# A pairwise-interaction tower: dense layers in four column groups, two-row-group diagonal products, respaced fillers behind the pair sums

## The chip, the cores and the metric

The program runs on one core of one Trainium2 chip. The metric is the device time of one execution in microseconds (us). The engines are called by the names that the profile gives them: PE (TensorE) with its weight loads PEld, DVE (VectorE), ACT (ScalarE), POOL (GpSimd) and SP, whose queue starts most of the transfers.

## The reference

Forty embedding fields of width 32 are looked up for 2048 rows, every pair of fields gives one number per row through its own 32x32 matrix, and a three-layer network runs on the 780 numbers and 16 dense inputs:

```python
e = stack([tbl_f[ids[:, f]] for f in range(40)], axis=1)      # 2048 x 40 x 32
i, j = triu_indices(40, k=1)                                  # 780 pairs
z = einsum('bke,kef,bkf->bk', e[:, i, :], W, e[:, j, :])      # 2048 x 780
h = concatenate([z, dense_ctx], axis=1)                       # 2048 x 796
h = maximum(h @ W_top1 + b_top1, 0)                           # 512
h = maximum(h @ W_top2 + b_top2, 0)                           # 256
y = h @ W_top3                                                # 2048 x 1
```

## The kernel before, in words

**Tiling.** The 2048 rows are four chunks `s` of N = 512. The 40 fields are ten groups of four, so a group's embeddings, transposed, fill 128 partitions (`eT[:, group]`, 32 partitions for each field). A pair of groups (gs, gd) with gd <= gs is one *step* `j`; there are 55 (`STEPS`), in rows of gs: the last step of each row is the *diagonal* one (gs = gd), ten in all: 0, 2, 5, 9, 14, 20, 27, 35, 44, 54.

**One step** has three parts. `make` (PE, L419) multiplies each source field's 32 partitions with its 32x128 weights: four matmuls, each in its own 32 rows of the array, into two PSUM *units* of 1024 columns in `ring` (three units deep). `multiply` (DVE, L282) multiplies each unit elementwise with the other group's `eT` into `prod` (five deep). `reduce` (PE, L445) adds up 32 partitions at a time with a 128x32 selection matrix, four matmuls in four groups of 32 columns of the array, accumulated into `zbank`. A diagonal step has one unit: `OWN` says which field multiplies which. Its two halves are made from 32 rows (L424) and from 96 rows (L425), and its `reduce` is two matmuls. Every float32 matmul of the program is two instructions in the trace, so `make` shows as x8.

**The order on PE** is written out by hand. Iteration j of chunk s issues `make(j + 1)`, then transposes (`turn`, L403), then *fillers*, then `reduce(j)`:

```python
for j in range(NJ):
    make(s, j + 1)                 # waits until multiply has freed the ring slots
    ... turn                       # transposes a gathered group
    ... mlp(s - 1, t, k, misc)     # dense layers of the chunk before, L460
    ... look_up(s + 1, g, k)       # one-hot lookups of the next chunk, L394
    ... mlp(s, 0, k, misc)         # chunk 3 only: its own first tile, early
    reduce(s, j)                   # waits for multiply(s, j)
```

The dense layers are 128x128 weights on 512 columns: 28 matmuls in layer 1 (4 outputs `t` of KT = 7), 8 in layer 2, and 2 with a single output column in layer 3. The lookups are 24 a chunk for the twelve small tables, each twelve bf16 matmuls in four column groups. At which j each filler stands is told by `MLP_AT`, `LOOKUP_AT`, `TURN_AT` (ranges or single steps). All fillers write one PSUM bank, `misc`, that ACT empties.

**The other engines.** DVE also builds the one-hot matrix `hot` of each lookup (L272), after `multiply` of the steps that `HOT_AT` lists; the builds of chunk s + 1 are made in chunk s, from `idb`, the ids broadcast to all partitions. `idb` is one buffer. SP refills it (L208), and in SP's queue that transfer stands behind a wait for the end of a chunk:

```python
for s in range(1, NS):
    for g in range(OHG):
        sp.wait_ge(hot_ready, (s - 1) * OHSTEPS + sum(kts[:g + 1]))
        load_ids_broadcast(s, g)
    sp.wait_ge(reduced, s * NU)
    sp.dma_start(dense[:], ctxT[s])
```

So the ids of chunk 2 are loaded when chunk 0 has been summed, and those of chunk 3 when chunk 1 has. POOL gathers the rows of the large tables. Behind the last chunk there is a tail: the rest of its dense layers, L460 into `ring`.

Of the kernel before, what the change touches and what calls it, by code (L numbers as in the profile page):

```python
# [7 lines left out]
P = 128  # L8
B = 2048
F = 40  # L10
D = 32
NS = 4
N = B // NS
NT = N // P
GS = P // D
# [6 lines left out]
STEPS = [(gs, gd) for gs in range(NG) for gd in range(gs + 1)]  # L22
ROW = [g * (g + 1) // 2 for g in range(NG + 1)]

OWN = [(0, 2, 0), (0, 3, 0), (1, 0, 0), (2, 1, 0), (3, 1, 1), (3, 2, 1)]
NJ = len(STEPS)
KT = (NJ + SPT - 1) // SPT
UNITS = [2 if gs != gd else 1 for gs, gd in STEPS]
# [4 lines left out]
RING = 3  # L33
PR = 5
OR = 6
ZR = 10
TWICE = OHG + 1
DENSE = 16
SELW = D + (SPT - 1) * SLOT
# [6 lines left out]


FIRST_TURN_AT = {g: ROW[g] - 2 for g in range(OHG, NG)}
TURN_AT = {4: 7, 5: 12, 6: 18, 7: 25, 8: 31, 9: 42}
NEXT_TURN_AT = 52  # L50
MLP_AT = [(1, 7), (8, 12), (19, 25), (26, 31), (36, 39), (39, 42), (43, 45)]
LOOKUP_AT = [(14, 18), (32, 36), (46, 50)]
FIRST_LOOKUP_AT = [(14, 18), (36, 40), (46, 50)]
FIRST_HOT_AT = [2, 4, 6, 8, 10, 12, 15, 16, 18, 20, 22, 24, 26, 28, 37, 38, 39, 40, 41, 42, 43, 44, 47, 48]
HOT_AT = [2, 4, 6, 8, 10, 12, 15, 16, 18, 20, 22, 24, 26, 28, 33, 34, 35, 37, 39, 41, 43, 45, 47, 48]
EARLY_AT = 46


def turns_at(s, j):

    table = TURN_AT if s else FIRST_TURN_AT
    found = [(s, g) for g in table if table[g] == j]
    return found + ([(s + 1, OHG)] if j == NEXT_TURN_AT and s < NS - 1 else [])


def mlp_at(s, j):

    if not s:
        return []
    return [(t, k) for t, (a, b) in enumerate(MLP_AT) for k in range(MLP_K[t])  # L70
            if a + k * (b - a) // MLP_K[t] == j]


# [5 lines left out]
    return [(g, k) for g, (a, b) in enumerate(spread) for k in range(kts[g]) if a + k * (b - a) // kts[g] == j]  # L79


def early_at(s, j):

    return [j - EARLY_AT] if s == NS - 1 and 0 <= j - EARLY_AT < KT - 1 else []


def misc_order(kts):
# [25 lines left out]
def build(nc, vocab, ids_oh, ids_g, ctxT, w_pairs, w1, w2, vecs, consts, small, tables, scratch, out):  # L113
# [1 line left out]
    KTM = max(kts)  # L115
    OHSTEPS = sum(kts)
    assert all(v == kts[i // GS] * PV for i, v in enumerate(vocab[:OHG * GS]))
    assert len(HOT_AT) == OHSTEPS
    nth = misc_order(kts)
    filled = filled_order(nth)  # L120

    with ExitStack() as ctx:
# [24 lines left out]
        zt = sb("zt", [P, ZR, N], F32)  # L147
        h1 = sb("h1", [P, H1 // P, N], F32)
        h2 = sb("h2", [P, H2 // P, N], F32)
        yrow = sb("yrow", [1, N], F32)  # L150
        dense = sb("dense", [DENSE, N], F32)


# [100 lines left out]
        @block.vector  # L254
        def _(dve):
            def rest_of_tables(g):
                dve.wait_ge(part_hi, g + 1)
                nc.vector.tensor_tensor(rest(g), stage(g), tsplit[g][0:PV, 0], ALU.subtract).then_inc(part_rest, 1)  # L258

            def low_tables(g):  # L260
                dve.wait_ge(part_mid, g + 1)
                nc.vector.tensor_tensor(tsplit[g][0:PV, 2], rest(g), tsplit[g][0:PV, 1],
                                        ALU.subtract).then_inc(part_lo, 1)

            def build_hot(s, n):
                g = next(i for i in range(OHG) if n < sum(kts[:i + 1]))
                k = n - sum(kts[:g])
                if k == 0:
                    dve.wait_ge(idb_in[g], s * 16 + 16)
                if s * OHSTEPS + n >= OR:  # L270
                    dve.wait_ge(hot_used, s * OHSTEPS + n - OR + 1)
                nc.vector.tensor_scalar(hot[0:PV, (s * OHSTEPS + n) % OR], idb[0:PV, g], vcol[g][0:PV, k:k + 1],  # L272
                                        None, ALU.is_equal).then_inc(hot_ready, 1)

            def multiply(s, j):
                gs, gd = STEPS[j]
                for u in range(s * NU + UOFF[j], s * NU + UOFF[j + 1]):
                    dve.wait_ge(u_ready, u + 1)
                    if u >= PR:
                        dve.wait_ge(reduced, u - PR + 1)  # L280
                    e_d = eT[:, e_slot(s, gd):e_slot(s, gd) + 1, :].to_broadcast([P, 2, N])
                    nc.vector.tensor_tensor(prod[:, u % PR], ring[:, u % RING], e_d, ALU.mult).then_inc(multiplied, 1)  # L282

            dve.wait_ge(idraw_in, 16)
            nc.vector.tensor_copy(idhalf[:], idraw[:]).then_inc(idhalf_ready, 1)
            rest_of_tables(0)
            low_tables(0)
            dve.wait_ge(con_in, 16)
            for n in range(OHSTEPS):
                if n in (OR, OR + kts[0]):  # L290
                    rest_of_tables(1 + n // (OR + kts[0]))
                if n in (OR + 1, OR + kts[0] + 1):
                    low_tables(1 + n // (OR + kts[0]))
                build_hot(0, n)
            for s in range(NS):
                for j in range(NJ):
                    multiply(s, j)
                    for n in range(OHSTEPS):
                        if s < NS - 1 and (HOT_AT if s else FIRST_HOT_AT)[n] == j:
                            build_hot(s + 1, n)  # L300

        @block.scalar
        def _(act):
# [21 lines left out]
            def finish_mlp(s, t, src, done):  # L325
                if t < H1 // P:
                    nc.scalar.activation(h1[:, t], src, ACT.Relu, bias=b1c[:, t:t + 1]).then_inc(done, 1)  # L327
                elif t < NM - 1:
                    m = t - H1 // P
                    nc.scalar.activation(h2[:, m], src, ACT.Relu, bias=b2c[:, m:m + 1]).then_inc(done, 1)  # L330
                else:
                    if s:
                        act.wait_ge(y_stored, s * 16)
                    nc.scalar.activation(yrow[:], src[0:1], ACT.Copy).then_inc(done, 1)

            def load_small(g):
                act.dma_start(stage(g), small[g].rearrange("p (f k d) -> p f k d", f=GS, d=D)).then_inc(small_in[g], 16)
# [17 lines left out]
            for s in range(NS):  # L355
                if s:
                    take_z(s - 1, KT - 1)
                for j in range(NJ):
                    k = z_tile_done(j - 1) if j else None
                    if k is not None:  # L360
                        take_z(s, k)
                    for group in turns_at(s, j):
                        take_group(*group)
                    for t, k in mlp_at(s, j):
                        if k == MLP_K[t] - 1:
                            act.wait_ge(misc_full, filled["mlp", s - 1, t] + 1)
                            finish_mlp(s - 1, t, misc[:], misc_taken)
                            if t == NM - 1:
                                act.wait_ge(misc_taken, nth["mlp", s - 1, t] + 1)
                                act.dma_start(out[s - 1], yrow[:]).then_inc(y_stored, 16)  # L370
                    for g, k in lookups_at(s, j, kts):
                        if k == kts[g] - 1:
                            take_group(s + 1, g)
# [2 lines left out]
                act.wait_ge(last_ready, t + 1)  # L376
                finish_mlp(NS - 1, t, last_dst(t), last_taken)
            act.wait_ge(last_taken, NM)
            act.dma_start(out[NS - 1], yrow[:]).then_inc(y_stored, 16)
            act.wait_ge(y_stored, NS * 16)  # L380

        @block.tensor
        def _(pe):
# [22 lines left out]
            def make(s, j):  # L406
# [10 lines left out]
                if gs != gd:  # L417
                    for a in range(GS):
                        mm = nc.tensor.matmul(ring[:, (u + a // 2) % RING, a % 2], wres[a * D:(a + 1) * D, j],  # L419
                                              eT[a * D:(a + 1) * D, e], start=True, stop=True)  # L420
                        if a % 2:
                            mm.then_inc(u_ready, 1)
                else:
                    nc.tensor.matmul(ring[:, u % RING, 1], wres[3 * D:P, j], eT[3 * D:P, e], start=True, stop=True)  # L424
                    mm = nc.tensor.matmul(ring[:, u % RING, 0], wres[0:3 * D, j], eT[0:3 * D, e], start=True, stop=True)  # L425
                    mm.then_inc(u_ready, 1)

            def reduce(s, j):
# [21 lines left out]
            def mlp(s, t, k, dst):  # L450
# [4 lines left out]
                elif t < NM - 1:  # L455
                    m = t - H1 // P
                    w, x = w2s[:, k, m * P:(m + 1) * P], h1[:, k]
                else:
                    w, x, dst = w3c[:, k:k + 1], h2[:, k], dst[0:1]
                return nc.tensor.matmul(dst, w, x, start=(k == 0), stop=(k == MLP_K[t] - 1))  # L460

            pe.wait_ge(con_in, 16)
            for g in range(OHG):
# [3 lines left out]
            for s in range(NS):  # L467
# [4 lines left out]
                for j in range(NJ):  # L472
# [3 lines left out]
                        make(s + 1, 0)  # L476
                    for group in turns_at(s, j):
                        turn(*group)
                    for t, k in mlp_at(s, j):
                        if k == 0:  # L480
                            pe.wait_ge(misc_taken, nth["mlp", s - 1, t])
# [5 lines left out]
                    for k in early_at(s, j):  # L487
                        if k == 0:
                            pe.wait_ge(misc_taken, nth["mlp", s, 0])
                        mlp(s, 0, k, misc[:])  # L490
                    reduce(s, j)

            for t in range(NM):
                if t == H1 // P:
                    pe.wait_ge(last_taken, H1 // P)
                elif t == NM - 1:
                    pe.wait_ge(last_taken, NM - 1)
                for k in range(0 if t else KT - 1, MLP_K[t]):
                    mm = mlp(NS - 1, t, k, last_dst(t))
                mm.then_inc(last_ready, 1)  # L500


def field_order(vocab):
# [93 lines left out]
```

## Time and profile before

| | |
|---|---|
| median of 3 runs | 776.43 us (774.4 to 776.69) |
| profiled execution, its own time | 776.17 us |
| span of its trace | 774.4 us |
| mean granted TensorE clock | 0.998 |
| PE busy in the span | 730.0 us (94%) |
| DVE busy | 545.6 us (70%) |
| POOL busy | 440.4 us (57%) |
| ACT busy | 67.0 us (9%) |

The span is that of the program's instructions; the execution's own time is 1.8 us more. Busy times add up the stretches in which an engine had at least one instruction under way; PE's matmuls overlap, so that a single one shows a longer time than it adds.

### The profile page before, as it was taken

How to read it: one execution, taken by the hardware profiler on the slowest of the kernel's cores; microseconds unless marked ns; L12 is line 12 of the kernel's file. 1: busy time of each engine (PE TensorE's matmuls, PEld its weight loads, DVE VectorE, ACT ScalarE, POOL GpSimd, SP SyncE). 2: the span in 40 equal slices, each digit the busy share in tenths (PEclk: the TensorE clock that was granted, in tenths of full speed). 3: DMA queues.
4: the chain of work that ended last, by engine and by line, in shares of the span. 5: the costliest groups of instructions: out<-in, count | busy, mean ns of one | idle time of the engine just before them, and what ended most of it. 6: DMA issues, size and time to landing. Idle time of an engine off the chain costs nothing.

```text
span 774.4 us, 11291 instructions
## 1 busy us (share of the span) xinstructions
PE 730.0 (94%) x4800; PEld 208.6 (27%) x4800; DVE 545.6 (70%) x503; ACT 67.0 (9%) x103; POOL 440.4 (57%) x452
## 2 busy tenths in 40 slices
PE   0699998999999999999999999999999999999998
PEld 0232222222222322322222322222322222222233
DVE  1868889898676777778667777777856676776710
ACT  2200000000000000010000000001000000001011
POOL 6777777777777777777777777777770000000000
PEclk9999999999999999999999999999999999999999
DMA  6950000000220000000050000000000000000000
GB/s 166 302 149 14 14 14 14 14 13 14 65 45 14 14 14 14 14 14 14 14 98 14 14 15 14 14 14 14 15 14 2 1 1 1 0 1 1 1 1 0
DMA packets 23696, 22.58 MB, mean 29 GB/s; under 512 B 7971, under 2 KB 22051, under 8 KB 23518
## 3 DMA queue, kind: packets, MB, share of 16 engines
q1 hardware_dynamic: 8768, 12.71, 6.4%
q0 software_dynamic: 14336, 7.37, 5.8%
q10 hardware_dynamic: 542, 1.77, 0.6%
q8 instruction: 38, 0.62, 0.3%
q14 instruction: 12, 0.10, 0.0%
HBM read 21.77 MB, written 0.06 MB: 28 GB/s over the span
## 4 chain that ended last, share of the span: by engine, by line
PE 87%; DVE 8%; DMA 3%; issue 2%; ACT 1%; DVEq 0%
PE ring L419 24%; PE zbank L445 23%; PE misc L460 15%; PE misc L394 8%; DVE prod L282 6%; PE ring L425 5%; PE ring L424 5%; PE ring L460 3%; PE misc L403 2%; DVE hot L272 1%; DMA scratch<-idhalf 1%; DMA idb<-scratch 1%; PE zbank L440 1%; DMA idraw<-ids_oh 0%; DVE zt L258 0%
## 5 line engine op out<-in xcount | busy, mean ns | idle before, releaser
L282 DVE TENSOR_TENSOR prod<-ring,eT 128x1024 f32<-128x1024 f32 x400 | 472.9, 1220 | 172.6 <-PE ring L419 124.1
L248 POOL DMA_INDIRECT enat<-table,idx x448 | 440.2, 982 | 139.5 <-issue 136.2
L445 PE MATMUL zbank<-prod,con 128*32 128x512 f32 x1600 | 237.6, 602 | 0.5 <-DVE prod L282 0.2
L419 PE MATMUL ring<-eT,wres 32*128 32x512 f32 x1440 | 205.3, 640 | 13.5 <-DVE prod L282 13.5
L419 PEld LDWEIGHTS ring<-eT,wres 32*128 32x128 f32 x1440 | 56.2, 182 | 167.0 <-DVE prod L282 110.0
L394 PE MATMUL misc<-hot,tsplit 125*32 125x512 bf16 x1152 | 72.9, 393 | 25.9 <-DVE hot L272 24.4
L460 PE MATMUL misc<-zt,w1s 128*128 128x512 f32 x182 | 95.3, 624 | 0.7 <-ACT zt L323 0.7
L272 DVE TENSOR_SCALAR hot<-idb,con 125x2048 bf16<-125x2048 f16 x96 | 72.6, 772 | 10.0 <-DMA idb<-scratch 10.0
L445 PEld LDWEIGHTS zbank<-prod,con 128*32 128x32 f32 x1600 | 38.5, 108 | 131.9 <-issue 71.5
L394 PEld LDWEIGHTS misc<-hot,tsplit 125*32 125x32 bf16 x1152 | 28.5, 99 | 79.4 <-issue 41.2
L460 PEld LDWEIGHTS misc<-zt,w1s 128*128 128x128 f32 x182 | 30.0, 188 | 59.8 <-issue 56.0
L425 PE MATMUL ring<-eT,wres 96*128 96x512 f32 x80 | 45.0, 645 | 0.0
L424 PE MATMUL ring<-eT,wres 32*128 32x512 f32 x80 | 44.8, 640 | 0.0
L313 ACT ACTIVATE eT<-misc 128x512 f32<-128x512 f32 x40 | 23.9, 598 | 202.3 <-PE misc L403 117.2
L323 ACT ACTIVATE zt<-zbank 128x512 f32<-128x512 f32 x28 | 16.7, 597 | 218.4 <-PE zbank L445 218.4
L460 PE MATMUL misc<-h,w2s 128*128 128x512 f32 x48 | 25.4, 631 | 0.0
L327 ACT ACTIVATE h<-misc,vec 128x512 f32<-128x512 f32 x13 | 9.0, 689 | 166.1 <-PE misc L460 166.1
L424 PEld LDWEIGHTS ring<-eT,wres 32*128 32x128 f32 x80 | 11.7, 182 | 33.1 <-DVE prod L282 17.6
L425 PEld LDWEIGHTS ring<-eT,wres 96*128 96x128 f32 x80 | 11.9, 188 | 30.3 <-issue 30.3
L460 PE MATMUL ring<-zt,w1s 128*128 128x512 f32 x42 | 18.2, 592 | 0.0
L403 PE MATMUL misc<-con,enat 128*128 128x128 f32 x112 | 18.0, 283 | 0.0
L403 PEld LDWEIGHTS misc<-con,enat 128*128 128x128 f32 x112 | 12.3, 141 | 19.6 <-issue 19.6
(25 smaller groups left out, 65.0 us busy)
## 6 DMA issues: line engine op xcount, KB each, us to landing
enat<-table,idx POOLq DMA_INDIRECT x448, 2.3
idb<-scratch SPq DMA_DIRECT2D x12, 512.0 KB, 10.6
w1s<-w SPq DMA_DIRECT2D x1, 1792.0 KB, 14.6
prod<-small ACTq DMA_DIRECT2D x3, 500.0 KB
wres<-w_pairs SPq DMA_DIRECT2D x1, 640.0 KB, 12.0
wres<-w_pairs SPq DMA_DIRECT2D x1, 576.0 KB, 10.8
wres<-w_pairs SPq DMA_DIRECT2D x1, 512.0 KB, 11.5
w2s<-w SPq DMA_DIRECT2D x1, 512.0 KB, 15.5
```

The lines of the kernel that those rows point to most:

```text
L248: pool.indirect_dma_start(out=enat[:, g - OHG, t, f * D:(f + 1) * D], out_offset=None, in_=tables[g * GS + f], in_offset=bass.IndirectOffs ...
L272: nc.vector.tensor_scalar(hot[0:PV, (s * OHSTEPS + n) % OR], idb[0:PV, g], vcol[g][0:PV, k:k + 1], None, ALU.is_equal).then_inc(hot_ready, 1)
L282: nc.vector.tensor_tensor(prod[:, u % PR], ring[:, u % RING], e_d, ALU.mult).then_inc(multiplied, 1)
L313: nc.scalar.activation(eT[:, e_slot(s, g)], misc[:], ACT.Copy).then_inc(misc_taken, 1)
L323: nc.scalar.activation(zt[:, (s * KT + k) % ZR], zbank[:], ACT.Copy).then_inc(z_taken, 1)
L394: mm = nc.tensor.matmul(misc[f * D:(f + 1) * D], tsplit[g][0:PV, part, f, k], hot[0:PV, n % OR, f], start=(k == 0 and part == 0), stop=(k ...
L403: mm = nc.tensor.transpose(misc[:, t * P:(t + 1) * P], enat[:, g - OHG, t], ident)
L419: mm = nc.tensor.matmul(ring[:, (u + a // 2) % RING, a % 2], wres[a * D:(a + 1) * D, j], eT[a * D:(a + 1) * D, e], start=True, stop=True)
L424: nc.tensor.matmul(ring[:, u % RING, 1], wres[3 * D:P, j], eT[3 * D:P, e], start=True, stop=True)
L425: mm = nc.tensor.matmul(ring[:, u % RING, 0], wres[0:3 * D, j], eT[0:3 * D, e], start=True, stop=True)
L445: mm = nc.tensor.matmul(zbank[a * D:(a + 1) * D], pick, prod[:, (u + a // 2) % PR, a % 2], start=fresh, stop=last, skip_group_check=True)
L460: return nc.tensor.matmul(dst, w, x, start=(k == 0), stop=(k == MLP_K[t] - 1))
```

## The change

1. `mlp` issues each matmul of layers 1 and 2 as four, of 32 output columns each, into the four 32-partition parts of the same output. Layer 3 becomes four matmuls of 128 rows of the batch, each into the first partition of one part, and `yrow` becomes 128x128.
2. The two halves of a diagonal `make` are 64 rows each; `OWN` is laid out for it.
3. `reduce(s, j)` stands ahead of the dense-layer and lookup fillers of the iteration.
4. The fillers are spaced otherwise, with tables of their own for the last chunk; the one-hot builds are spaced by a formula, `hots_at`, in place of `HOT_AT`; `ZR` is 12.
5. In the tail, layer 2 starts before the last output of layer 1 is taken, and layer 3 before the last of layer 2.

```diff
-OWN = [(0, 2, 0), (0, 3, 0), (1, 0, 0), (2, 1, 0), (3, 1, 1), (3, 2, 1)]
+OWN = [(1, 0, 0), (0, 2, 0), (1, 3, 0), (3, 0, 1), (2, 1, 1), (3, 2, 1)]
+HALF = P // 2
-ZR = 10
+ZR = 12
-TURN_AT = {4: 7, 5: 12, 6: 18, 7: 25, 8: 31, 9: 42}
-NEXT_TURN_AT = 52
-MLP_AT = [(1, 7), (8, 12), (19, 25), (26, 31), (36, 39), (39, 42), (43, 45)]
-LOOKUP_AT = [(14, 18), (32, 36), (46, 50)]
+TURN_AT = {4: 7, 5: 13, 6: 19, 7: 26, 8: 34, 9: 42}
+LAST_TURN_AT = {4: 7, 5: 13, 6: 19, 7: 26, 8: 34, 9: 39}
+NEXT_TURN_AT = 53
+MLP_AT = [(1, 7), (14, 19), (20, 26), (35, 42), (43, 46), (46, 49), (49, 51)]
+LAST_MLP_AT = [(1, 7), (8, 13), (14, 19), (20, 26), (27, 30), (30, 34), (36, 38)]
+LOOKUP_AT = [(8, 13), (27, 34), (50, 53)]
 FIRST_LOOKUP_AT = [(14, 18), (36, 40), (46, 50)]
-FIRST_HOT_AT = [2, 4, 6, 8, 10, 12, 15, 16, 18, 20, 22, 24, 26, 28, 37, 38, 39, 40, 41, 42, 43, 44, 47, 48]
-HOT_AT = [2, 4, 6, 8, 10, 12, 15, 16, 18, 20, 22, 24, 26, 28, 33, 34, 35, 37, 39, 41, 43, 45, 47, 48]
-EARLY_AT = 46
+EARLY_AT = [40, 42, 44, 46, 48, 50]
...
+def hots_at(s, kts):
+    used = [j for j in range(NJ) for _ in lookups_at(s, j, kts)]
+    return [min(used[n], max(used[n - OR] + 1 if n >= OR else 0, n * NJ // len(used))) for n in range(len(used))]
...
-                    nc.tensor.matmul(ring[:, u % RING, 1], wres[3 * D:P, j], eT[3 * D:P, e], start=True, stop=True)
-                    mm = nc.tensor.matmul(ring[:, u % RING, 0], wres[0:3 * D, j], eT[0:3 * D, e], start=True, stop=True)
+                    for h in range(2):
+                        mm = nc.tensor.matmul(ring[:, u % RING, h], wres[h * HALF:(h + 1) * HALF, j],
+                                              eT[h * HALF:(h + 1) * HALF, e], start=True, stop=True)
...
-                    w, x, dst = w3c[:, k:k + 1], h2[:, k], dst[0:1]
-                return nc.tensor.matmul(dst, w, x, start=(k == 0), stop=(k == MLP_K[t] - 1))
+                    for a in range(GS):
+                        mm = nc.tensor.matmul(dst[a * D:a * D + 1, 0:P], w3c[:, k:k + 1], h2[:, k, a * P:(a + 1) * P],
+                                              start=(k == 0), stop=(k == MLP_K[t] - 1))
+                    return mm
+                for a in range(GS):
+                    mm = nc.tensor.matmul(dst[a * D:(a + 1) * D], w[:, a * D:(a + 1) * D], x,
+                                          start=(k == 0), stop=(k == MLP_K[t] - 1))
+                return mm
...
                     for group in turns_at(s, j):
                         turn(*group)
+                    reduce(s, j)
                     for t, k in mlp_at(s, j):
...
-                    reduce(s, j)
...
+            pe.wait_ge(last_taken, H1 // P - 1)
+            for t in range(H1 // P, NM - 1):
+                for k in range(H1 // P - 1):
+                    mlp(NS - 1, t, k, last_dst(t))
+            pe.wait_ge(last_taken, H1 // P)
+            for t in range(H1 // P, NM - 1):
+                mlp(NS - 1, t, H1 // P - 1, last_dst(t)).then_inc(last_ready, 1)
+            for k in range(H2 // P):
+                pe.wait_ge(last_taken, H1 // P + k + 1)
+                mm = mlp(NS - 1, NM - 1, k, last_dst(NM - 1))
+            mm.then_inc(last_ready, 1)
```

## Rows read from the trace of the kernel before

**Rows 1.** Time by stretch: start and chunks 0 to 3, then the tail.

```profile
core 0: us, PE busy (x) PEld busy (x) DVE busy (x) ACT busy (x) POOL busy (x), PEclk, DMA share, GB/s
0.00:45.56 45.56, 19.64 (x289) 8.74 (x289) 23.75 (x31) 8.71 (x9) 32.58 (x36) 0.96 0.87 242
45.56:204.61 159.05, 148.96 (x1136) 40.81 (x1132) 134.67 (x125) 10.76 (x18) 121.87 (x123) 1.00 0.10 18
204.61:387.00 182.39, 181.45 (x1203) 51.46 (x1201) 135.04 (x124) 14.88 (x24) 138.80 (x144) 1.00 0.11 23
387.00:569.38 182.38, 181.44 (x1203) 51.45 (x1201) 135.11 (x124) 14.87 (x24) 138.80 (x144) 1.00 0.13 23
569.38:743.60 174.22, 171.46 (x921) 45.31 (x920) 117.06 (x99) 13.08 (x21) 8.31 (x9) 1.00 0.01 2
743.60:774.40 30.80, 27.02 (x62) 10.83 (x61) 0.00 (x0) 4.71 (x7) 0.00 (x0) 1.00 0.00 1
```

**Rows 2.** Chain that ended last, 410 to 436 us: start us, us, what.

```profile
415.13 1.72 PE misc L460 x4
416.85 0.99 PE zbank L445 x8
417.84 1.07 PE ring L419 x8
418.91 1.91 PE misc L460 x4
...
425.79 1.07 PE ring L419 x8
426.86 1.06 PE misc L460 x2
427.92 1.00 PE zbank L445 x8
428.91 1.07 PE ring L419 x8
429.98 0.59 PE misc L403 x4
430.57 1.00 PE zbank L445 x8
431.56 1.05 PE ring L424 x2
432.62 1.06 PE ring L425 x2
```

**Rows 3.** The same chain, 314 to 330 us: lookups.

```profile
316.58 1.41 PE misc L394 x24
317.99 0.86 PE zbank L445 x8
```

**Rows 4.** The same chain, 62 to 67 us, in chunk 0.

```profile
65.37 1.23 DVE prod L282
66.59 0.04 issue
66.64 1.14 PE ring L419 x8
```

**Rows 5.** Timeline of DVE, 62 to 70 us: start us, us, instructions.

```profile
62.43 2.36 DVE L282 TENSOR_TENSOR prod<-ring,eT 128x1024 f32<-128x1024 f32 x2 [1.28 <-PE ring L419]
64.71 0.74 DVE L272 TENSOR_SCALAR hot<-idb,con 125x2048 bf16<-125x2048 f16 x1
65.37 4.80 DVE L282 TENSOR_TENSOR prod<-ring,eT 128x1024 f32<-128x1024 f32 x4
```

**Rows 6.** Timelines, 200 to 222 and 386 to 397 us: SP and the first builds.

```profile
204.72 0.34 SPq L236 DMA_DIRECT2D dense<-ctxT  x1
205.11 1.53 SPq L208 DMA_DIRECT2D idb<-scratch  x3
...
210.72 0.88 DVE L272 TENSOR_SCALAR hot<-idb,con 125x2048 bf16<-125x2048 f16 x1 [0.61 <-DMA idb<-scratch]
...
394.93 0.84 DVE L272 TENSOR_SCALAR hot<-idb,con 125x2048 bf16<-125x2048 f16 x1 [2.44 <-DMA idb<-scratch]
```

**Rows 7.** Time by stretch around the one fall of the clock.

```profile
34.00:38.40 4.40, 2.25 (x36) 0.55 (x28) 3.94 (x6) 1.37 (x2) 3.48 (x4) 1.00 1.05 397
38.40:41.80 3.40, 3.02 (x32) 1.35 (x36) 3.40 (x7) 0.29 (x1) 2.49 (x4) 0.50 0.98 381
```

**Rows 8.** Timeline of the tail.

```profile
762.39 7.13 PE L460 MATMUL ring<-h,w2s 128*128 128x512 f32 x16 [0.78 <-ACT h L327]
...
770.30 1.88 PE L460 MATMUL ring<-h,vec 128*1 128x512 f32 x4 [0.78 <-ACT h L330]
...
772.22 0.59 ACT L334 ACTIVATE yrow<-ring 1x512 f32<-1x512 f32 x1 [1.97 <-PE ring L460]
```

**Rows 9.** Groups of instructions by line and shape: weight loads.

```profile
L445 PEld LDWEIGHTS zbank<-prod,con 128*32 128x32 f32 x1600 | 38.5, 108 | 131.9 <-issue 71.5 <-DVE prod L282 46.6 <-ACT zt L323 6.4
```

More of the change, by code:

```diff
@@ L48 @@
 FIRST_TURN_AT = {g: ROW[g] - 2 for g in range(OHG, NG)}
-TURN_AT = {4: 7, 5: 12, 6: 18, 7: 25, 8: 31, 9: 42}
-NEXT_TURN_AT = 52
-MLP_AT = [(1, 7), (8, 12), (19, 25), (26, 31), (36, 39), (39, 42), (43, 45)]
-LOOKUP_AT = [(14, 18), (32, 36), (46, 50)]
+TURN_AT = {4: 7, 5: 13, 6: 19, 7: 26, 8: 34, 9: 42}
[4 more added lines that the diff above has]
+LOOKUP_AT = [(8, 13), (27, 34), (50, 53)]
 FIRST_LOOKUP_AT = [(14, 18), (36, 40), (46, 50)]
-FIRST_HOT_AT = [2, 4, 6, 8, 10, 12, 15, 16, 18, 20, 22, 24, 26, 28, 37, 38, 39, 40, 41, 42, 43, 44, 47, 48]
-HOT_AT = [2, 4, 6, 8, 10, 12, 15, 16, 18, 20, 22, 24, 26, 28, 33, 34, 35, 37, 39, 41, 43, 45, 47, 48]
-EARLY_AT = 46
+EARLY_AT = [40, 42, 44, 46, 48, 50]
 def turns_at(s, j):
-    table = TURN_AT if s else FIRST_TURN_AT
+    table = FIRST_TURN_AT if s == 0 else LAST_TURN_AT if s == NS - 1 else TURN_AT
     found = [(s, g) for g in table if table[g] == j]
@@ L69, in mlp_at @@
         return []
-    return [(t, k) for t, (a, b) in enumerate(MLP_AT) for k in range(MLP_K[t])
+    spread = LAST_MLP_AT if s == NS - 1 else MLP_AT
+    return [(t, k) for t, (a, b) in enumerate(spread) for k in range(MLP_K[t])
             if a + k * (b - a) // MLP_K[t] == j]
@@ L79, in lookups_at @@
     return [(g, k) for g, (a, b) in enumerate(spread) for k in range(kts[g]) if a + k * (b - a) // kts[g] == j]
+def hots_at(s, kts):
+    used = [j for j in range(NJ) for _ in lookups_at(s, j, kts)]
+    return [min(used[n], max(used[n - OR] + 1 if n >= OR else 0, n * NJ // len(used))) for n in range(len(used))]
 def early_at(s, j):
-    return [j - EARLY_AT] if s == NS - 1 and 0 <= j - EARLY_AT < KT - 1 else []
+    return [k for k in range(KT - 1) if s == NS - 1 and EARLY_AT[k] == j]
 def misc_order(kts):
@@ L117, in build @@
     assert all(v == kts[i // GS] * PV for i, v in enumerate(vocab[:OHG * GS]))
-    assert len(HOT_AT) == OHSTEPS
     nth = misc_order(kts)
@@ L149, in build @@
         h2 = sb("h2", [P, H2 // P, N], F32)
-        yrow = sb("yrow", [1, N], F32)
+        yrow = sb("yrow", [P, P], F32)
         dense = sb("dense", [DENSE, N], F32)
@@ L295, in _ @@
             for s in range(NS):
+                hot_steps = hots_at(s, kts)
                 for j in range(NJ):
                     multiply(s, j)
-                    for n in range(OHSTEPS):
-                        if s < NS - 1 and (HOT_AT if s else FIRST_HOT_AT)[n] == j:
+                    for n, at in enumerate(hot_steps):
+                        if at == j:
                             build_hot(s + 1, n)
@@ L333, in finish_mlp @@
                         act.wait_ge(y_stored, s * 16)
-                    nc.scalar.activation(yrow[:], src[0:1], ACT.Copy).then_inc(done, 1)
+                    nc.scalar.activation(yrow[:], src[:, 0:P], ACT.Copy).then_inc(done, 1)
             def load_small(g):
@@ L369, in _ @@
                                 act.wait_ge(misc_taken, nth["mlp", s - 1, t] + 1)
-                                act.dma_start(out[s - 1], yrow[:]).then_inc(y_stored, 16)
+                                act.dma_start(out[s - 1], yrow[0:P:D]).then_inc(y_stored, 16)
                     for g, k in lookups_at(s, j, kts):
@@ L378, in _ @@
             act.wait_ge(last_taken, NM)
-            act.dma_start(out[NS - 1], yrow[:]).then_inc(y_stored, 16)
+            act.dma_start(out[NS - 1], yrow[0:P:D]).then_inc(y_stored, 16)
             act.wait_ge(y_stored, NS * 16)
@@ L490, in _ @@
                         mlp(s, 0, k, misc[:])
-                    reduce(s, j)
[L493 to L498, printed above, removed]
+            for t in range(H1 // P):
+                for k in range(0 if t else KT - 1, KT):
                     mm = mlp(NS - 1, t, k, last_dst(t))
                 mm.then_inc(last_ready, 1)
+            pe.wait_ge(last_taken, H1 // P - 1)
[9 more added lines that the diff above has]
+            mm.then_inc(last_ready, 1)
 def field_order(vocab):
@@ L590 @@
     scratch = nc.dram_tensor("scratch", (noh * B,), F16, kind="Internal").ap()
-    out = nc.dram_tensor("y", (NS, 1, N), F32, kind="ExternalOutput").ap()
+    out = nc.dram_tensor("y", (NS, GS, P), F32, kind="ExternalOutput").ap()
     build(nc, vocab, ap["ids_oh"], ap["ids_g"], ap["ctxT"], ap["w_pairs"], ap["w1"], ap["w2"], ap["vecs"],
```

## The prediction, on record before the changed kernel ran

> **What bounds the kernel now.** I read the time by stretch first, with the stretches cut where the first off-diagonal product of a chunk starts [rows 1]. In chunks 1 and 2 PE is busy 181.4 of 182.4 us and DVE 135: these chunks are PE's. In chunk 0 PE is busy 149 of 159 us and DVE 134.7: nobody is full, the two hand units to and fro. Chunk 3 is PE's again (171.5 of 174.2), and the tail of 30.8 us has PE alone. The clock is at full speed in all of them. POOL's gathers end in chunk 3's first microseconds and nobody waits for them.
>
> Then the chain that ended last, which in the PE-bound chunks is simply a list of PE's work, with prices [rows 2]. A product of an off-diagonal step adds 1.07 us, its pair sum 1.00, a transposed group 0.59. A filler matmul of the dense layers adds 0.86 (half of 1.72, where it follows the 96-row half), but the first after an off-diagonal product 1.06, and two 1.91: 0.20 more for the change from 32-row to full weights. A diagonal product is 1.05 + 1.06, its two halves one after the other. Two lookups add 1.41, and the pair sum behind them only 0.86 [rows 3]: both are in four column groups, so the pair sum's 0.14 of entry is gone. One lookup after the entry is thus 0.64.
>
> In chunk 0 most steps are bare. A product starts 0.04 us after the first of two units is multiplied and gives its own units about 1.17 later [rows 4]; with 1.23 for the multiply a bare step takes 2.45, whatever PE could do. DVE's own need is less: two units take 2.36 with the last one's full length, so they follow each other by 1.14, 2.28 a step; a one-hot build delays the next unit by 0.66 [rows 5].
>
> **The change part by part.** *Diagonal products.* No row shows a 64-row product. If its halves run side by side, as the four 32-row ones do, it takes the 1.07 of those; if not, the 2.11 of today's two halves [rows 2]. I take 1.07, since both 32-row and 32-column tiles of this kernel run side by side. It saves 1.04 in each of ten steps a chunk where PE binds. The Trainium skill, "TensorEngine Tiling (Array Packing)", Available Configurations, lists 64x128 as two independent tiles; by it the sum is the lower one.
>
> *Fillers in column groups, behind the pair sum.* The pair sum has just entered this mode, so a filler adds 0.86 each and the 0.20 of entry goes. In column groups, two float32 rounds plus entry take 1.00 in the pair sum, and two lookups keep the pace of their columns for six rounds [rows 2, 3]; so four 32-column matmuls should cost what one full one does. The cost from above: each round needs four 32-column loads of 108 ns [rows 9], eight a filler, 0.86 us if all of them stood open. I take zero. The Trainium skill, "TensorE: Matmul & The Clock Gate", Part 3, says that a weight load overlaps running matmuls only where the row group differs; column groups share all rows, so by it every filler would be dear. The lookups' 1.41 for 24 matmuls speaks against it.
>
> *Layer 3* becomes 128 columns instead of 512: two matmuls from 1.72 to a quarter, 0.43.
>
> *The pair sum ahead of the filler* loses cover: it needs both units of step j, ready 1.17 + 1.14 + 1.23 + 0.04 = 3.58 after step j's product started. Where the step before took 2.9 (one filler), that lies under the next product. It shows only after a bare step, and once where the diagonal product of step 2 follows the bare first iteration (0.4 a chunk). Builds are hidden with one filler: 2.28 + 0.66 = 2.94 against 2.93.
>
> *Chunks 1 and 2*, each: 55 products 58.9, 55 pair sums 55.0, 7 transposes 4.1, dense rows 1.0, 36 fillers 31.0, layer 3 0.4, 24 lookups of 0.64 15.4: 165.7 us. Waits: 0.4 (above); 0.2 for the layer-3 step (one short filler against 2.45); 0.3 where builds meet steps with one lookup (2.94 against 2.71); 0.5 at iteration 50, where a lookup wants `misc` right behind layer 3, past an ACT copy. 167.1 against 182.4.
>
> *The ids.* This is the part that speaks against the change. `hots_at` puts the first build of each chunk at step 0; it was at step 2. That build needs `idb`, and SP refills it only when the chunk before has been summed: the transfers are issued 0.5 us into chunk 1, and the first lands 6.1 us in (210.72 less 204.61); in chunk 2 7.9 us in (394.93 less 387.00) [rows 1, 6]. Today DVE comes to that build after step 2 and waits 0.61 and 2.44 in time it has to spare. Now it comes there before the chunk's first product is even ready, and queued behind it are the multiplies of step 1, then PE's pair sum of step 1, and behind that, since the order is turned, the fillers that would have covered it. The pair sum starts at 6.1 + 0.7 for the build + 2.36 = 9.2 us instead of 3.6: 5.6 us lost in chunk 1; 11.1 instead of 3.6, 7.5 us, in chunk 2. Chunk 0's ids come early, and chunk 3 builds none. PE has no later slack to win it back.
>
> PE then stands still 6 and 8 us. The one fall of the clock in this trace, to 1.2 GHz for 3.4 us, follows a stretch in which PE worked 2.25 of 4.4 us [rows 7]. So each stall probably brings one more; half of 3.4 is 1.7 us, 3.4 for two. Bounds: nothing if the low clock lies inside the stall, 6.8 if it lasts twice as long.
>
> *Chunk 0* as differences: seven iterations with diagonal product and transposes go from 2.11 + 0.44 + 0.99 = 3.54 (0.44 since today the transposes need no entry there) to 1.07 + 0.59 + 1.00 = 2.66: -6.2. The first two iterations give -1.2, the product that ends the chunk -1.0, the turn moved from iteration 52 to 53 -1.0. Builds come on worse places: the long diagonals that hid some are shorter, +1.2. Lookup steps are unchanged (1.07 + 1.00 + 1.28 against 3.34). Sum -8.2, 151 us; with doubt about the hand-overs 149 to 153.
>
> *Chunk 3*: 54 products 57.8, 55 pair sums 55.0, 6 transposes 3.5, dense rows 1.0, 42 fillers 36.1, layer 3 0.4, the last `zt` copy and filler 1.7: 155.5. Spreading the early fillers leaves seven bare steps (0.38 each), two nearly bare (0.16), and 1.2 in pair sums that wait behind them: 4.2. 159.7 against 174.2.
>
> *Tail*, 30.8 us: the first wait of 0.78 is covered by six layer-2 matmuls, layer 3's 1.88 becomes 0.4 and is half covered, two weight entries of 0.1, and ACT's last copy has 128 columns for 512 (no row; 0 to 0.5, I take 0.25) [rows 8]. 28.1.
>
> *Sum of the span*: 45.6 + 151.0 + 167.1 + 5.6 + 167.1 + 7.5 + 159.7 + 28.1 + 3.4 = 735.1 us, against 774.4. The profiled execution's own time is 1.8 more than its span and 0.3 under the median, so 736.9; I say 736.5.
>
> **The rivals.** *Halves in series.* The 64-row products run one after the other, at today's 2.11: 40 times 1.04 less some cover, about +39: 775 us, no change. For it: today's two halves do so. Against: they have different row sizes, and equal tiles run side by side. 0.07.
>
> *Open weight loads* (the slower side). 144 fillers (108, 6 early, 30 in the tail), each with eight loads of 108 ns: 0.86 x 144 = +124, some 860 us. It decides from 0.28 us a filler on, where the 40 us gained are used up. For it: eight instructions more per filler and the same rows in every group. Against: lookups and pair sums. 0.05.
>
> *No stall at the ids.* Either the transfer lands sooner or DVE's wait is covered after all: 736.5 less 13.1 and 3.4, 720 us. Against: the landings are in the trace, and nothing in the order lets DVE pass a build. 0.08.
>
> **How the numbers follow.** My forecast has 0.80. Its own range is the terms' bounds: clock 0 to 6.8, chunk 0 +-2, waits of turned pair sums +-2 a chunk, landings +-2: 728 to 746. Taking in the third case, 719 to 747; the first two stay out (0.12). A change under 0.3% (2.3 us) can't be told from none. Faster: the forecast, the third case and 0.02 of the first, whose cover may leave a few us, 0.90; within 0.3%: 0.04 of the first; slower: its last 0.01 and the second, 0.06.
>
> **What would show it.** In the trace after: diagonal products (line `ring<-eT`) 1.07 in the chain, two units side by side; fillers as x8 adding 0.86, with no gap to the pair sum; DVE waiting for `idb` some 6.7 us at the start of chunk 1 and 8.5 in chunk 2, and a pair sum of PE starting 9 and 11 us into them; a half clock just behind; chunks of 151, 173, 175 and 160 us, and a tail of 28. The prediction is wrong if chunks 1 and 2 show no such wait, or if a filler adds over 1 us.

## The result and the profile after

The changed kernel takes 735.4 us (median of 4 runs, 732.97 to 736.64) against 775.41 (4 runs): a ratio of 0.948, 95% interval 0.9447 to 0.9514. 736.5 was forecast. The profiled execution took 736.64, its span is 734.8, against 735.1 summed.

Time by stretch, cut at the same places as [rows 1]; the columns are those of [rows 1]:

```profile
0.00:46.86 46.86, 22.23 (x288) 9.45 (x288) 24.06 (x31) 8.71 (x9) 33.49 (x36) 0.93 0.80 242
46.86:197.21 150.35, 139.11 (x1136) 37.77 (x1132) 134.01 (x125) 10.65 (x18) 115.00 (x117) 1.00 0.09 17
197.21:372.25 175.04, 168.00 (x1430) 46.79 (x1428) 132.69 (x124) 14.56 (x24) 133.60 (x137) 0.98 0.14 23
372.25:546.85 174.60, 167.50 (x1431) 46.74 (x1429) 132.86 (x124) 14.55 (x24) 133.47 (x136) 0.98 0.13 23
546.85:706.40 159.55, 155.78 (x1194) 39.78 (x1196) 116.82 (x99) 12.77 (x21) 26.45 (x28) 1.00 0.02 4
```

| stretch | before | forecast | after |
|---|---|---|---|
| start | 45.6 | 45.6 | 46.9 |
| chunk 0 | 159.0 | 151.0 | 150.3 |
| chunk 1, with its wait and clock | 182.4 | 174.4 | 175.0 |
| chunk 2, with its wait and clock | 182.4 | 176.3 | 174.6 |
| chunk 3 | 174.2 | 159.7 | 159.6 |
| tail (to the span's end) | 30.8 | 28.1 | 28.4 |

In both traces the stretch of chunk 0 starts one product earlier than the other chunks, with the diagonal product of step 0. The start is 1.3 us longer than before, and nothing in the traces puts that down to the change: its clock is at 1.2 GHz for 6.8 us (37.3 to 44.1) where before it was for 3.4 [rows 7]. In the seven experiments below whose clock does not fall there, the start takes 43.2 to 44.6 us.

PE is busy 7 us less than the length of chunks 1 and 2, where before it was busy to within 1. The chain that ended last shows the new prices, 436 to 452 us:

```profile
437.35 0.86 PE misc L476 x8
438.21 1.06 PE ring L435 x4
439.27 0.59 PE misc L413 x4
439.85 0.99 PE zbank L456 x8
440.85 1.07 PE ring L429 x8
...
445.69 1.00 PE zbank L456 x8
446.69 0.86 PE misc L476 x8
```

(L429 is the product of an off-diagonal step, L435 the diagonal product, L456 the pair sum, L476 the dense-layer fillers, L413 a transpose, L281 a one-hot build and L291 the multiply.) The diagonal product is one piece of 1.06 where [rows 2] had 1.05 + 1.06. A filler behind the pair sum adds 0.86, without entry. The timeline at the start of chunk 1 shows what the forecast held against the change:

```profile
197.71 1.53 SPq L217 DMA_DIRECT2D idb<-scratch  x3
...
199.27 1.13 PE L435 MATMUL ring<-eT,wres 64*128 64x512 f32 x4
203.87 0.75 DVE L281 TENSOR_SCALAR hot<-idb,con 125x2048 bf16<-125x2048 f16 x1 [7.29 <-DMA idb<-scratch]
204.54 3.48 DVE L291 TENSOR_TENSOR prod<-ring,eT 128x1024 f32<-128x1024 f32 x3
206.94 0.20 PEld L456 LDWEIGHTS zbank<-prod,con 128*32 128x32 f32 x8 [7.37 <-DVE prod L291]
206.94 1.94 PE L456 MATMUL zbank<-prod,con 128*32 128x512 f32 x8 [6.54 <-DVE prod L291]
...
208.65 3.24 PE L476 MATMUL misc<-zt,w1s 128*32 128x512 f32 x16
```

DVE waits 7.29 us for the ids, PE 6.54 for DVE. Then the pair sum and the fillers take about twice their time: its 1.94 is a 1.07 at full speed. The granted clock says why:

```profile
199.27:204.50 5.23, 1.13 (x6) 0.30 (x4) 0.63 (x1) 0.00 (x0) 3.94 (x5) 1.00 1.00 147
204.50:211.40 6.90, 4.46 (x24) 0.99 (x24) 4.18 (x5) 0.00 (x0) 5.38 (x6) 0.51 0.80 127
374.31:378.60 4.29, 1.12 (x6) 0.29 (x4) 0.00 (x0) 0.00 (x0) 3.17 (x4) 1.00 0.98 141
378.60:385.40 6.80, 3.36 (x16) 0.79 (x20) 4.90 (x5) 0.00 (x0) 5.28 (x6) 0.50 0.91 155
```

It is at 1.2 GHz for 6.8 us in each of the two chunks, after PE has worked 1.1 of 5.2 us in chunk 1 and 1.1 of 4.3 in chunk 2. Iteration 1, from the diagonal product of step 2 to the next product, thus lasts 12.55 us in chunk 1 (199.27 to 211.82) and 12.10 in chunk 2, against 4.25 in chunk 3, which builds nothing.

### The profile page after: what moved, and what is told of

The parts are those of the page before. It is cut to its first block, busy times and chain, and to the rows that moved or that the text cites. A ratio compares the mean times of both kernels' runs of the same rounds, so it can differ in the third digit from the quotient of the medians.

```text
span 734.8 us, 13113 instructions
## 1 busy us (share of the span) xinstructions
PE 678.2 (92%) x5712; PEld 188.0 (26%) x5712; DVE 540.4 (74%) x503; ACT 65.7 (9%) x103; POOL 442.0 (60%) x452
## 4 chain that ended last, share of the span: by engine, by line
PE 83%; DVE 9%; DMA 4%; issue 2%; ACT 1%; SPq 0%; DVEq 0%
PE zbank L456 25%; PE ring L429 25%; PE misc L476 14%; PE misc L404 8%; DVE prod L291 7%; PE ring L435 5%; PE ring L476 3%; DMA idb<-scratch 3%; PE misc L413 2%; DVE hot L281 2%; DMA scratch<-idhalf 1%; PE zbank L451 1%; DMA idraw<-ids_oh 0%; DVE zt L267 0%; ACT tsplit L353 0%
## 5 line engine op out<-in xcount | busy, mean ns | idle before, releaser
L291 DVE TENSOR_TENSOR prod<-ring,eT 128x1024 f32<-128x1024 f32 x400 | 471.2, 1218 | 128.7 <-PE ring L429 107.8
L456 PE MATMUL zbank<-prod,con 128*32 128x512 f32 x1600 | 235.6, 609 | 15.5 <-DVE prod L291 15.2
L429 PE MATMUL ring<-eT,wres 32*128 32x512 f32 x1440 | 205.3, 640 | 12.1 <-DVE prod L291 11.7
L476 PE MATMUL misc<-zt,w1s 128*32 128x512 f32 x728 | 107.9, 606 | 0.7 <-ACT zt L333 0.7
L404 PE MATMUL misc<-hot,tsplit 125*32 125x512 bf16 x1152 | 80.8, 403 | 25.4 <-DVE hot L281 23.9
L429 PEld LDWEIGHTS ring<-eT,wres 32*128 32x128 f32 x1440 | 56.2, 182 | 148.5 <-DVE prod L291 111.2
L281 DVE TENSOR_SCALAR hot<-idb,con 125x2048 bf16<-125x2048 f16 x96 | 71.1, 760 | 21.8 <-DMA idb<-scratch 21.3
L456 PEld LDWEIGHTS zbank<-prod,con 128*32 128x32 f32 x1600 | 34.2, 108 | 168.8 <-DVE prod L291 99.3
L435 PE MATMUL ring<-eT,wres 64*128 64x512 f32 x160 | 45.2, 641 | 0.0
L476 PEld LDWEIGHTS misc<-zt,w1s 128*32 128x32 f32 x728 | 26.0, 112 | 58.2 <-issue 56.6
L476 PE MATMUL misc<-h,w2s 128*32 128x512 f32 x192 | 26.6, 593 | 0.0
L435 PEld LDWEIGHTS ring<-eT,wres 64*128 64x128 f32 x160 | 12.0, 184 | 30.6 <-DVE prod L291 14.3
L413 PE MATMUL misc<-con,enat 128*128 128x128 f32 x112 | 18.4, 286 | 0.0
L476 PE MATMUL ring<-zt,w1s 128*32 128x512 f32 x168 | 18.2, 592 | 0.0
L413 PEld LDWEIGHTS misc<-con,enat 128*128 128x128 f32 x112 | 11.7, 141 | 21.2 <-ACT h L337 9.1
L476 PEld LDWEIGHTS misc<-h,w2s 128*32 128x32 f32 x192 | 6.6, 110 | 14.4 <-issue 14.4
L476 PEld LDWEIGHTS ring<-zt,w1s 128*32 128x32 f32 x168 | 5.5, 110 | 12.6 <-issue 12.6
## 6 DMA issues: line engine op xcount, KB each, us to landing
wres<-w_pairs SPq DMA_DIRECT2D x1, 640.0 KB, 12.2
```

The lines of the kernel that those rows point to most:

```text
L404: mm = nc.tensor.matmul(misc[f * D:(f + 1) * D], tsplit[g][0:PV, part, f, k], hot[0:PV, n % OR, f], start=(k == 0 and part == 0), stop=(k ...
L413: mm = nc.tensor.transpose(misc[:, t * P:(t + 1) * P], enat[:, g - OHG, t], ident)
L435: mm = nc.tensor.matmul(ring[:, u % RING, h], wres[h * HALF:(h + 1) * HALF, j], eT[h * HALF:(h + 1) * HALF, e], start=True, stop=True)
L456: mm = nc.tensor.matmul(zbank[a * D:(a + 1) * D], pick, prod[:, (u + a // 2) % PR, a % 2], start=fresh, stop=last, skip_group_check=True)
L476: mm = nc.tensor.matmul(dst[a * D:(a + 1) * D], w[:, a * D:(a + 1) * D], x, start=(k == 0), stop=(k == MLP_K[t] - 1))
```

## The experiments

Each ran five times beside the kernel before; their ratios stand in the last table.

**Builds later.** In `hots_at`:

```diff
-max(used[n - OR] + 1 if n >= OR else 0, ...)
+max(used[n - OR] + 1 if n >= OR else 2, ...)
```

> The changed kernel with its first two one-hot builds of each chunk at step 2 instead of 0 and 2; nothing else. Theory (the wait for the ids, with the clock that falls in it, costs 8 us in each of chunks 1 and 2): the builds wait in time that DVE has to spare, the first iterations of chunks 1 and 2 take the 4.25 us of chunk 3 instead of 12.55 and 12.10, no half clock there, 719 us (735.4 less 16.2). Rival (something else is late there, PE's products or the dense layers' tile): the stretch stays above 8 us, over 727 us.

Measured: 718.24 us. The timeline at the start of chunk 1:

```profile
196.60 1.13 PE L435 MATMUL ring<-eT,wres 64*128 64x512 f32 x4
...
198.13 1.07 PE L456 MATMUL zbank<-prod,con 128*32 128x512 f32 x8 [0.40 <-DVE prod L291]
...
201.32 1.41 DVE L281 TENSOR_SCALAR hot<-idb,con 125x2048 bf16<-125x2048 f16 x2 [2.11 <-DMA idb<-scratch]
```

DVE still waits 2.11 us for the ids, but with three units multiplied, and the next product comes at 200.84: iteration 1 takes 4.24, in chunk 2 as well, and the clock stays full. Of the 18.6 us between the profiled spans, 2.3 are the start of the execution (44.55 for 46.86, not of this edit) and 0.35 chunk 0, whose builds also move. Chunks 1 and 2 give 8.1 and 7.9, 16.0 together, where the prediction had put 16.5 on wait and clock (13.1 + 3.4). The two chunks now take 166.96 and 166.72 us, for the 167.1 that it summed without them. The rival falls.

**Ids ahead in SP's queue.**

```diff
-            for s in range(1, NS):
-                for g in range(OHG):
+            for s in range(1, NS + 1):
+                for g in range(OHG if s < NS else 0):
...
-                sp.wait_ge(reduced, s * NU)
-                sp.dma_start(dense[:], ctxT[s]).then_inc(dense_in, 16)
+                if s > 1:
+                    sp.wait_ge(reduced, (s - 1) * NU)
+                    sp.dma_start(dense[:], ctxT[s - 1]).then_inc(dense_in, 16)
```

> The changed kernel with SP's queue reordered: the ids of chunk s + 1 are asked for when the builds that read the old ones are done, ahead of the wait for the end of chunk s - 1; the builds stay at step 0. Theory: the ids land in the middle of the chunk before, the wait is gone, 719 us as with the later builds, within 1.5. Rival (the build at step 0 costs by its place, also without a wait): 2 us or more above the kernel with later builds.

Measured: 718.47 us, the same as with later builds; chunks 1 and 2 take 166.73 us each. (In the kernels with the ids ahead, the line numbers are one higher than in the changed one.) The queue's timeline has the ids of chunk 2 asked for from 87.81 us on; before, they were behind the end of chunk 0:

```profile
87.81 92.01 SPq L217 DMA_DIRECT2D idb<-scratch  x3
194.12 0.34 SPq L246 DMA_DIRECT2D dense<-ctxT  x1
```

So the build at step 0 costs nothing in these chunks by its place; what it waited for stood behind a wait that it had no need of.

**The pair sum behind the fillers again.** `reduce(s, j)` moved back to the end of the iteration, all else as changed.

> The changed kernel with the pair sum back behind the fillers; all else as changed. Theory (column groups alone save the entry, the order saves nothing and uncovers waits): a filler step stays 2.92 (1.07 + 1.00 + 0.86), two fillers of 0.86 cover part of each wait for the ids, bare steps lose less: 731 us. Rival (the pair sum must come first for fillers to be cheap): 0.14 to 0.20 more in some 100 filler steps, 750 us.

Measured: 730.12 us. The chain, 264 to 276 us:

```profile
268.00 1.07 PE ring L429 x8
269.07 1.00 PE misc L476 x8
270.06 0.86 PE zbank L456 x8
```

The filler now pays the entry (1.00) and the pair sum none (0.86): 2.93 in either order. The entry is paid once for the two, since both are in column groups. Of the 5.7 us between the spans, 3.0 are the start. In iteration 1 of chunk 1 two fillers cover part of the wait, 9.06 for 12.55, but the half clock now lies over the product of iteration 2 too, 4.42 for 2.91: 2.0 us gained. Iterations 11, 12, 32 and 33 take 1.4 us more, and the chunk gains only 0.9 (174.13 for 175.04). The median met the expected number, but partly by the start; the two experiments with the ids ahead and another order, below, take the rest apart.

**PE kept busy.** Ahead of the pair sum of step 1, in chunks 1 and 2:

```diff
+                    if j == 1 and s in (1, 2):
+                        pe.wait_ge(misc_taken, nth["mlp", s - 1, 0])
+                        for _ in range(6):
+                            for a in range(GS):
+                                nc.tensor.matmul(misc[a * D:(a + 1) * D], w1s[:, 0, a * D:(a + 1) * D],
+                                                 zt[:, ((s - 1) * KT) % ZR], start=True, stop=True)
```

> The changed kernel with six dense-layer products computed into misc and thrown away (5.1 us of PE work at full clock) ahead of the pair sum of step 1 in chunks 1 and 2; the result is unchanged. It keeps PE busy while it would wait for the ids. Theory (2.2 us of each 8 is the half clock, not the wait): no half clock there, 4.4 us less, 731 us. Rival (the wait is all, the half clock lies inside it): 735 or a little more.

Measured: 729.66 us. By stretch, from the diagonal product on in chunk 1:

```profile
197.40:204.50 7.10, 6.45 (x54) 1.76 (x52) 2.44 (x3) 0.00 (x0) 5.50 (x6) 1.00 0.93 155
204.50:208.50 4.00, 3.36 (x32) 0.99 (x32) 2.38 (x3) 0.00 (x0) 3.09 (x4) 1.00 0.82 140
```

The same wait, with discarded work in it, and no half clock. Iteration 1 takes 10.42 and 10.28 us instead of 12.55 and 12.10. So the half clock cost 2.1 and 1.8 us, 3.9 of the 16.2; the wait proper is 6.2 and 6.0. Of the 5.8 us between the spans 1.6 are the start, and 4.2 remain, for 4.4 expected.

**The diagonal products alone**, on the kernel before: `OWN`, `HALF` and the two 64-row halves of the diff, nothing else.

> The kernel before with only the diagonal products as two halves of 64 rows (with its OWN). Theory: 1.04 less in each of 39 diagonal iterations, some of it covered in chunk 0: 735 us, as much as the whole change. Rival (the gain of the whole change is shared evenly with the fillers and their spacing): 755 us.

Measured: 738.24 us, 36.5 less than the 774.72 beside it. Chunks of 149.8, 173.0 and 173.0 us. The expected 735 was 3 us too low. In chunk 1 it is 9.4 less, not 10.4, because five iterations in which a dense-layer filler (L462 here) follows the diagonal product, 1, 4, 8, 19 and 26, give 0.85 and not 1.05. The chain in iteration 1:

```profile
196.74 1.06 PE ring L426 x4
197.80 1.91 PE misc L462 x4
199.71 1.00 PE zbank L447 x8
```

Behind the 96-row half two fillers took 1.72 [rows 2]; behind the 64-row product they take 1.91. The 0.20 of entry, which the fillers did not pay there before, comes back. In the whole change it doesn't, since the pair sum stands between.

**The column groups alone**, on the kernel before: `mlp` and `yrow` of the diff, with the pair sum last and the old spacing.

> The kernel before with only the dense layers in column groups, the pair sum still behind the fillers, layer 3 as in the change. Theory (entry saved without the order): 75 filler iterations behind 32-row products lose 0.20 each, 15 us; layer 3 four times 1.3 and its ACT copy, 5 to 6: 754 us. Rival (the order is needed): only layer 3, 769 us.

Measured: 757.16 us, 17.6 less. A pair of fillers behind a 32-row product, 226 to 240 us:

```profile
232.33 1.07 PE ring L419 x8
233.40 1.85 PE misc L464 x16
235.26 0.85 PE zbank L445 x4
```

1.85 + 0.85 for 1.91 + 0.98 in the kernel before. It needs no new order. The expected 754 was 3 us too low, and most of that is layer 3: iterations 43 to 45 take 8.67 us against 9.29, 0.6 a chunk for the 1.3 reckoned, since two of the three now take the 2.45 or 2.92 that DVE allows them; the tail gains 1.0.

**Ids ahead and the pair sum last together.**

> The changed kernel with both the ids ahead in SP's queue and the pair sum behind the fillers. Theory: the 718.5 of the first, less what the sum ahead of the fillers uncovers apart from the ids, 0.4 in chunk 3 and 0.05 to 0.2 behind bare steps: 717 us. Rival (the order matters only through the ids): 718.5.

Measured: 716.82 us, but not for the reason given. Between the profiled spans are only 0.5 us (715.0 for 715.5 with the ids ahead alone): the start gives 0.2, chunks 0 and 3 give 1.3, and chunks 1 and 2 take 1.1 back. Chunks 1 and 2 are longer than with the ids ahead alone (167.3 against 166.7 each), although iteration 1 falls from 4.24 to 3.77. Iterations 11, 12, 32 and 33 rise from 3.36, 2.74, 2.72, 2.72 to 3.84, 2.92, 3.18, 2.92. In the chain, iteration 11:

```profile
227.09 0.75 DVE hot L282
227.84 2.26 DVE prod L292 x2
230.10 0.67 DVE hot L282
230.77 0.04 issue
230.81 0.83 PE misc L405 x12
231.65 0.86 PE zbank L457 x8
```

There `hots_at` builds a one-hot in the step whose lookup reads it. With the lookup ahead of the pair sum, PE waits for the build (230.10 + 0.67, and the lookup follows); with the sum ahead, the sum covers the build. Nor is the order a matter of the ids alone, as the rival had it.

**The old spacing.** The changed kernel with the tables of before.

> The changed kernel with the tables of before (turns, dense layers, lookups, builds, early ones at 46 to 51); the builds then start at step 2. To compare with the changed kernel whose builds start at step 2 (718.2). Theory (even spacing is worth only the bare steps it fills, three of 0.38 in each of chunks 1 and 2, less a 0.5 hand-over each): 1 to 2 us more, 720. Rival (even spacing carries the gain): over 725 us.

Measured: 719.12 us, 0.9 above the changed kernel with builds from step 2, less than two medians of this kernel can tell apart. Chunks 1 and 2 are longer by 0.8 and 1.0 (167.76 each against 166.96 and 166.72), which is what the bare steps less the hand-over were to be worth. Even spacing carries about 2 us. As the change was made, with its first build at step 0, the new tables cost 16 us more than the old ones (735.4 against 719.12).

**The pair sum between.** Dense fillers ahead of it, lookups behind it, the ids ahead in SP's queue.

```diff
                     for k in early_at(s, j):
                         ...
+                    reduce(s, j)
                     for g, k in lookups_at(s, j, kts):
                         look_up(s + 1, g, k)
```

> The changed kernel with the ids ahead in SP's queue and the pair sum between: dense-layer fillers ahead of it, lookups behind it. Theory (a dense filler covers the pair sum's wait for DVE; a lookup whose build stands in the same step is covered by the pair sum): iteration 1 takes 3.77 as with the sum last, iterations 11, 12, 32 and 33 take 3.36, 2.74, 2.72, 2.72 as with the sum first; spans of chunks 1 and 2 of 166.3 us against 166.7 and 167.3, in all 716 us. Rival (the two orders differ by something else, a mode change for instance): no iteration shorter than the better of the two orders, and some longer.

Measured: 714.32 us. Iteration 1 takes 3.77, the four iterations 3.36, 2.74, 2.72, 2.72, and chunks 1 and 2 165.6 us each, shorter than in either order. Iterations 10 to 12:

```profile
225.49 0.65 PE misc L405 x12
226.14 1.07 PE ring L430 x8
227.22 1.00 PE zbank L457 x8
228.21 1.30 PE misc L405 x24
```

These save 0.5 us a chunk against the ids ahead alone, as expected. Another 0.7 was not expected and belongs to neither side of the theory: iteration 50, where a lookup waits for ACT to take layer 3 out of `misc`, falls from 4.87 to 4.20, under the 4.78 of the order with the sum last. With the ids ahead alone the chain runs over ACT:

```profile
343.97 1.05 PE zbank L457 x8
345.02 0.26 PE misc L473 x8
...
345.31 0.29 ACT yrow L345
...
345.64 2.12 PE misc L405 x36
```

With the pair sum between layer 3 (L473) and the lookups (L405), the sum covers ACT's copy:

```profile
343.08 0.33 PE misc L473 x8
343.41 0.86 PE zbank L457 x8
344.27 1.95 PE misc L405 x36
```

The two make 1.1 us a chunk, 165.6 for 166.7; chunk 3 gives 0.8.

| kernel | median us | ratio to before, 95% |
|---|---|---|
| changed | 735.4 | 0.948 (0.9447 to 0.9514) |
| builds from step 2 | 718.24 | 0.9261 (0.9242 to 0.928) |
| ids ahead | 718.47 | 0.9265 (0.9246 to 0.9284) |
| sum behind fillers | 730.12 | 0.9422 (0.94 to 0.9444) |
| PE kept busy | 729.66 | 0.9414 (0.9392 to 0.9435) |
| diagonal alone | 738.24 | 0.9525 (0.9511 to 0.9539) |
| columns alone | 757.16 | 0.9774 (0.9758 to 0.9791) |
| ids ahead, sum last | 716.82 | 0.9253 (0.9238 to 0.9267) |
| old spacing, builds from 2 | 719.12 | 0.9286 (0.9271 to 0.9302) |
| ids ahead, sum between | 714.32 | 0.9219 (0.9202 to 0.9236) |

## Why the prediction was right

The mechanism and the sum held; that the sum came within 0.3 us of the span is in part luck. The stretches missed by +1.3 (start), -0.7 (chunk 0), +0.6 (chunk 1), -1.7 (chunk 2), -0.1 (chunk 3) and +0.3 (tail), and these cancel. The start, for one, was taken over from the trace before and came out longer by a fall of the clock that the forecast did not contain.

- *Diagonal products in parallel*: 1.06 in the chain, against 1.07 taken, and 36.5 us by themselves. With the 17.6 of the column groups alone that is 54.1, of the 56.3 that the change gains with builds from step 2. The halves in series, 2.11, fall.
- *Column groups*: 0.86 a filler, loads hidden. The rule of the Trainium skill that was weighed here ("TensorE: Matmul & The Clock Gate", Part 3: a load overlaps only with another row group) does not hold for these matmuls: 64 matmuls of layer 2 in the tail took 7.05 us, 16 full ones 7.13 [rows 8]. The tail before spoke against it already, for there too the loads of full weights all use the same rows, and yet the 16 matmuls in 7.13 us stand without a gap, though a load of these (L460) takes 0.19 us.
- *The wait for the ids*: 5.6 and 7.5 were taken (7.4 by its own terms, 7.9 + 0.7 + 2.36 - 3.6), 6.2 and 6.0 measured. The landing in chunk 2 was mis-sized: 7.9 us from [rows 6] against 6.6 here (378.87 less 372.25), that in chunk 1 at 6.1 against 6.7 (203.87 less 197.21). Each is a single landing of one execution, and that the two sums, 13.1 and 12.2, came out so near is luck.
- *The half clock*: 3.4 us taken, 3.9 measured, but with another make-up: each fall lasted 6.8 us, twice the one in [rows 7], and a third of it in chunk 1, half in chunk 2, lay over PE standing still. That the cost came near the 3.4 taken is therefore luck too; it lies inside the bounds given, 0 to 6.8.
- *Chunk 0*: 150.3 for 151.0. Six of the seven iterations with transposes took 2.64 for the 2.66 reckoned (iteration 8, 67.97 to 70.61), iteration 26 2.92; the first two, the last and the moved turn gave what was said, and the builds on worse places cost about 0.5 where 1.2 was taken.
- *Hand-over at iteration 50*: 4.87 us against 4.21 of work (1.07 + 1.00 + 0.22 + 3 x 0.64), 0.7 for the 0.5 taken. With the pair sum between, it is gone (4.20).
- *Tail*: 28.4 for 28.1. ACT's last copy took 0.28 instead of 0.59, 0.31 saved where 0.25 was taken. The terms named for the tail give 28.3 and not 28.1 if the two entries of 0.1 are costs.

Two slips of the working did no harm. The sum gives 736.9 for the profiled execution, and the 0.4 down to the stated 736.5 has no reason behind it. And the bounds of the terms, added up, are wider than the range given: 3.4 for the clock, 2 for chunk 0, 2 for the landings and 2 for each chunk with turned pair sums make some 13 us to either side, against 8.5 and 9.5.

What the prediction did not see is that the order of pair sum and fillers has two sides. It counted what the sum lost by coming first, and not what the lookups gained: where a build and its lookup share a step, the sum first covers 0.2 to 0.5 us. This hardly touched the total. Nor did it see that the lookups could stand behind the sum and the dense layers ahead of it, which was worth 21 us against the change as made when the ids come early (714.32 for 735.4), 4 of them by the order. Nor did it say that the columns need no new order for their gain; its sentence that the 0.20 of entry goes is true in both orders.

## What to carry to other kernels

When work is respaced, look up for each moved consumer what its data waits for in the transfer queue, not only when its own engine is free: a build moved two steps earlier ran into a transfer issued behind an unrelated wait, and took 16 us of a gain of 56. Put work that divides the array in the same way side by side, in whichever order hides the waits; the entry is paid once per group. When a product changes its row count, look at what follows it: a filler that paid no entry behind 96 rows paid 0.20 us behind 64. An operation that waits for another engine belongs behind work that is ready, and ahead of work whose own input is still being made.

## What the runs showed of the hardware

- Two 64-row float32 products side by side take what four 32-row ones take: 1.06 against 1.07 us. A 32-row and a 96-row one take 1.05 + 1.06, one after the other [rows 2].
- Four 128x32 float32 matmuls with the same moving operand, 512 columns, take 0.86 us behind other work in column groups, as one 128x128 does behind full weights. Their eight weight loads don't show.
- A full 128x128 float32 matmul added 0.20 us more behind 32-row or 64-row products (1.06; two 1.91), and nothing more behind a 96-row one (two 1.72).
- An ACT copy of 128x128 from PSUM took 0.28 us (line 344 of the changed kernel), of 128x512 0.60 (line 323) and of 1x512 0.59 [rows 8].
- After a stretch in which PE worked 1.1 of 5.2 us the clock fell to 1.2 GHz for 6.8 us, though PE had taken up its work 4.4 us before the end of it. With discarded matmuls in that stretch it did not fall.
